# Graph attention and expert FFN on one core: the adjacency comparison moves from VectorE to GpSimd

**Profile.** How to read it: one execution, slowest core, us unless ns; L and a number is a source line. 1 busy time by engine, 2 the same in 40 slices (tenths; PEclk the granted TensorE clock), 3 DMA queues, 4 the chain that set the end, 5 groups by cost and what they waited for, 6 DMA issues and landing times. The chain is left out here.

```text
span 688.5 us, 17144 instructions
## 1 busy us (share of the span) xinstructions
PE 609.9 (89%) x4170; PEld 501.1 (73%) x4171; DVE 511.0 (74%) x2133; ACT 462.0 (67%) x972; POOL 405.7 (59%) x553
## 2 busy tenths in 40 slices
PE   3889999999999999999999750699999999999993
PEld 2667777777777777777777530598889889888993
DVE  4698999999999999999998635355555656555561
ACT  1569999999999999998999750445354444535450
POOL 5133767676767667676766445046556565555566
PEclk9999999999999999999999975799999999999998
DMA  5531212121312121212110002122223232232321
GB/s 142 139 91 49 77 53 88 50 91 50 90 52 90 53 87 54 85 57 82 59 53 30 20 28 79 48 62 75 80 66 83 70 81 72 66 84 64 80 56 31
DMA packets 66327, 47.61 MB, mean 69 GB/s; under 512 B 9144, under 2 KB 60856, under 8 KB 66259
## 3 DMA queue, kind: packets, MB, share of 16 engines
q1 hardware_dynamic: 56626, 29.15, 16.0%
q0 software_dynamic: 8480, 17.13, 7.8%
q10 hardware_dynamic: 1152, 0.54, 0.3%
HBM read 29.13 MB, written 18.17 MB: 69 GB/s over the span
## 5 line engine op out<-in xcount | busy, mean ns | idle before, releaser
L424 POOL DMA_INDIRECT rows<-rowb,desti x128 | 140.4, 1097 | 106.8 <-DVE desti L1095 75.6
L837 ACT ACTIVATE hT<-ps,b1f 128x512 f32<-128x512 f32 x136 | 93.4, 690 | 126.6 <-PE ps L571 125.6
L451 POOL DMA_INDIRECT out<-xb,desti x136 | 132.8, 977 | 49.3 <-issue 49.3
L689 PE MATMUL ps<-wd,hT 128*128 x1088 | 126.9, 275 | 0.0
L569 PE MATMUL ps<-xT_hi,w_hi 128*128 128x512 f32 x264 | 115.7, 438 | 9.7 <-ACT xT_hi L777 3.0
L689 PEld LDWEIGHTS ps<-wd,hT 128*128 128x128 f32 x1088 | 124.2, 192 | 0.1
L570 PE MATMUL ps<-xT_hi,w_lo 128*128 128x512 f32 x264 | 106.6, 404 | 0.0
L571 PE MATMUL ps<-xT_lo,w_hi 128*128 128x512 f32 x264 | 106.5, 403 | 0.0
L786 ACT ACTIVATE hT<-ps,b1f 128x512 f32<-128x512 f32 x128 | 81.3, 693 | 1.9 <-PE ps L571 1.5
L1192 DVE TENSOR_TENSOR xT_lo<-ps,xT_hi 128x512 fp32r<-128x512 f32 x34 | 23.5, 691 | 70.8 <-ACT xT_hi L828 56.3
L569 PEld LDWEIGHTS ps<-xT_hi,w_hi 128*128 128x128 f32 x264 | 50.9, 193 | 28.6 <-issue 11.3
(11 more groups left out here) (149 smaller groups left out, 1342.9 us busy)
## 6 DMA issues: line engine op xcount, KB each, us to landing
rowb<-rows SPq DMA_DIRECT2D x132, 66.0 KB
xb<-x SPq DMA_DIRECT2D x32, 256.0 KB, 2.9
adjb<-adj SPq DMA_DIRECT2D x32, 256.0 KB, 3.3
out<-xb,desti POOLq DMA_INDIRECT x136, 2.3
rows<-rowb,desti POOLq DMA_INDIRECT x128, 2.3
bd<-L_ffn_bd SPq DMA_DIRECT2D x1, 512.0 KB, 6.4
rows<-padrow ACTq DMA_DIRECT2D x4, 66.0 KB, 1.7
rows<-padrow SPq DMA_DIRECT2D x4, 66.0 KB, 2.1
```

The source lines that it names most:

```text
L424: nc.gpsimd.indirect_dma_start(rows[:, :], bass.IndirectOffsetOnAxis(desti[:, g.ring, b:b + 1], 0), rowb[:, g.ring, b, :], None, bounds_ch ...
L451: nc.gpsimd.indirect_dma_start(out_rows[:, :], bass.IndirectOffsetOnAxis(ctok[:, q.ring, b:b + 1], 0), cout[:, q.ring, b, :], None, bounds ...
L689: m = nc.tensor.matmul(bank(B_Y + q.two)[:, b, :], chT[:, q.two, h, b * P:(b + 1) * P], wd[:, bass.ds(w * (NCH * C) + h * C, C)], start=(h ...
L837: nc.scalar.activation(chT[:, q.two, h, :], ps[:, B_CHID + h, :], ACT.Gelu, bias=b1f[:, h:h + 1]).then_inc(C_["hid"], 1)
```

**Old kernel.**

| what | before |
| --- | --- |
| time, median of 3 runs | 688.82 us (688.27 to 690.43) |
| the profiled execution's own time | 690.29 us |
| its span in the profile | 688.5 us |
| busy share of the span: PE, DVE, ACT, POOL | 89%, 74%, 67%, 59% |
| busy in the 40 us from 220 to 260 us: PE, DVE, ACT, POOL | 38.52, 39.09, 37.67, 28.19 us |
| granted clock in that stretch | 1.00 |
| one slot, from one start of `fn` on DVE to the next | 250.74 to 262.33 us |
| first mask matmul of PE in the slot that starts there | 263.31 us |

**Computes.**

```python
def gnn(feat, adj, W, a_1, a_2, a_12, W_1, W_2):
    h = feat @ W
    logits = swapaxes(h @ a_1) + h @ a_2 + (h @ a_12) @ swapaxes(h)
    e = leaky_relu(logits, 0.2)
    e = where(adj > 0, e, -9e15)
    h_prime = softmax(e, axis=-1) @ feat
    return elu(feat @ W_1 + h_prime @ W_2)

def ffn(x, W1, b1, Wg, bg, Wd, bd):        # 8 experts, one per token
    H = gelu(x @ W1 + b1)
    probs = softmax(H @ Wg + bg)
    e = argmax(probs)
    return probs[e] * (H @ Wd[e] + bd[e])

x = x + gnn(layernorm(x), adj, ...)
x = x + ffn(layernorm(x), ...)
```

**Modification.** The comparison `adj <= 0`, int32 into bf16, leaves VectorE's slot and becomes the last operation of GpSimd's slot of the same number, for the same group (t-1), with the same waits: the adjacency has landed, and the logits of the group two before are done. The buffers and the waits of the other engines are as before.

```diff
@@ GpSimd's part
+            def mask(t):
+                g = back(t, 1, NG)
+                if g is None:
+                    return
+                hold(pool, landed(adj_in[g.two], g, 1), of(S["lg_ps"], g, 2))
+                nc.gpsimd.tensor_scalar(maskb[:, g.two], adjb[:, g.two], 0, None, ALU.is_le).then_inc(S["mask_ok"], 1)
...
                 minus_one(t)
                 number(t)
+                mask(t)
@@ VectorE's part
-            def d_mask(t):
-                g = back(t, 1, NG)
-                if g is None:
-                    return
-                plain(dve, landed(adj_in[g.two], g, 1))
-                after(dve, S["lg_ps"], g, 2)
-                V.tensor_scalar(maskb[:, g.two], adjb[:, g.two], 0, None, ALU.is_le).then_inc(S["mask_ok"], 1)
...
                 d_max(t)
                 d_gate(t, 2)
-                d_mask(t)
                 d_gate(t, 3)
```

**Effect.** New time over old: 1.0119, so slower.

The changed kernel takes 697.09 us (median of 4 runs, 696.34 to 698.32), against 688.67 us for the kernel before measured with it: ratio 1.0119, 95% interval 1.0095 to 1.0142. It is 8.4 us slower. Its profiled execution took 696.70 us, with a span of 694.9 us.

What follows compares the result with a forecast made beforehand. The prediction took a ring through VectorE and GpSimd, 11.6 us per slot, to bound the steady graph stage. +0.3 for `fn` less 0.05 credit gave +0.25 us per slot, over 30 slots +7.5 us: 696 us, range 686 to 706.

Steps and rivals of the forecast that it cites:

- the ring of VectorE and GpSimd: Steady graph stage: `desti` releases the sends, the inverse deviation follows, then `xn`, `fn` and next `desti`; slot 11.6 us.
- VectorE's time buys next to nothing: In front of `xn`: the 0.43 us per slot taken from VectorE turns nearly all into waiting for GpSimd.
- The credit: Gain per slot from VectorE's 0.43 us taken away in front of `xn`: at most 0.05 us.
- `fn` loses 0.3 us: VectorE's `fn`, running beside GpSimd's mask, was expected to lose 0.3 us per slot.
- The mask as long as GpSimd's other 128x512 operation, 0.62 us: On GpSimd before the sends: mask starts near 262.85, ends near 263.5 after 0.62 us; sends aren't late.
- The lateness held by the slack of TensorE and ScalarE: TensorE's mask matmul waits from 263.31 until about 263.6; its and ScalarE's slack, about half a microsecond each, should hold.
- The prediction's own worse case: Int32 comparison takes 0.9 us, or late logits reach `gs` through ScalarE: 0.5 us per slot, 704 us.
- The sum: Steady slots: +0.3 - 0.05 = +0.25 us per slot, over 30 slots +7.5 us: 696 us.
- The other side, that VectorE is the true limit (683 us): `fn` isn't held up, VectorE is the limit, 0.2 us per slot come back: 683 us; chance of faster 0.15.

**Why the prediction was right, and where its steps were off.**

The main cause of the measured loss, 688.67 to 697.09 us, is that the comparison takes 1.56 us on GpSimd, against 0.43 us on VectorE, at the end of GpSimd's slot. There it costs in two ways. It holds up one of VectorE's four `fn` operations, 634 ns instead of 340, on the ring of VectorE and GpSimd through `fn`, `desti`, the sends and `xn`. And it is ready too late for TensorE. The two were taken away one after the other: the mask made one slot earlier, at the same place, took the slot from 12.00 to 11.88 us; starting it, besides, only when `fn` is done took the slot from 11.88 to 11.58 us. So 0.12 us went with the lateness and 0.30 us with the hold, in this order. No run took away the hold and kept this lateness, so the shares may be others in the other order. With the comparison cut to a quarter, 0.54 us, at the same place, both costs vanished (slot 11.58 us, 687.45 us beside 692.03 us for the kernel before on that chip).

**VectorE's time buys next to nothing: right.** The prediction took the slot for a ring: VectorE's `desti`, the indices of a group's rows, releases GpSimd's sends, GpSimd's inverse deviation behind them releases VectorE's `xn`, and `fn` and the next `desti` follow. The comparison stood in front of the wait before `xn`. With the comparison left out of the kernel altogether, `xn` waited 0.27 us per slot for GpSimd, and the slot was 11.58 us against 11.64. The credit was put at 0.05 us at most; it is 0.06, and not as VectorE's time: in some slots VectorE's comparison had held up GpSimd's first step of the inverse deviation (0.69 us instead of 0.22), and these slots of 11.8 to 12.0 us are gone. VectorE was busy 39 of 40 us and was still not worth relieving.

**`fn` loses 0.3 us: right in size.** It went from 1.10 to 1.40 us. The forecast came from the same effect beside GpSimd's other 128x512 operation. But not each slot's 0.30 us is new: the kernel before had `fn` at 1.41 us in 8 of 24 slots.

**The mask as long as GpSimd's other 128x512 operation, 0.62 us: wrong.** That one is fp32 to fp32; the comparison, int32 to bf16, took 1.56 us, 2.5 times as long. The Trainium skill, in the GPSIMD Engine Reference, section 3.1, gives 769 ns, measured, for 512 elements as the best case of GpSimd's loop; this case's rows stand on both sides of it, 619 ns for the fp32 operation of 512 elements per partition and 1556 ns for the comparison. Whether a comparison of the full size that took 0.62 us would have held `fn` up, no run shows: the fp32 operation of that length did, the comparison of a quarter of the size, 0.54 us, left `fn` at 1.10 us. So the right 0.3 us came with a wrong length.

**The lateness held by the slack of TensorE and ScalarE: wrong.** The prediction let the mask be ready 0.3 us after TensorE wanted it, out of about half a microsecond of slack (before, TensorE waited 0.51 us per slot for VectorE's `pr`, ScalarE's relu 0.59 us for TensorE). With the mask at 1.56 us, TensorE waited 0.93 us for it, more than its slack, ScalarE's relu 1.08 us, and VectorE's `gs`, which needs ScalarE's exp, 0.64 us. Read on from there in the order of the instructions, `gs` and `fn` lead to the sends, and they to GpSimd's next mask but one, so this is a second ring, over two slots of 12.00 us. With three tiny operations in the mask's place on GpSimd, 1.77 us long, and TensorE waiting for them, `fn` took 1.11 us and the slot was 12.01 us: lateness of that size can do as much by itself. (This slot is a mean; most slots alternated between 12.26 and 11.74 us, a period of two.) The prediction's own worse case named both a longer comparison and this path, and put them at 704 us, with twice the loss. Both came true, and the loss was 0.36 us per slot and not 0.5: the costs didn't add up. My reading, which no run separates further, is that the two rings share `fn` and the longer sets the slot. An estimate from the slots above: without the hold the ring over two slots would be 24.00 less 0.30 us long, so 11.85 us per slot, still above 11.58.

**The sum.** Forecast were 0.25 us per slot over 30 slots, 7.5 us, so 696 us. Measured are 0.36 us over the 23 steady slots, 8.3 us, and 697.09 us. That the time came within about 1 us of the forecast is in part luck. The direction and the hold on `fn` were right; but the loss per slot was forecast too low, since the lateness was missing from the likeliest case, and the number of slots too high. Besides, the lateness alone might have made most of this loss, had `fn` not been held up.

**The other side, that VectorE is the true limit (683 us): refuted.** With the comparison left out of the kernel, the slot was only 0.06 us shorter and the median 691.17 us, beside 690.25 us for the kernel before.

**What to carry to other kernels.**

A full engine may still have its slack in front of a wait; ask which wait ends last behind the work you take away, before you pay for taking it away. When work moves to GpSimd, price it by rows with the same types in and out, and look at what VectorE runs beside it. An operation that a pipeline can afford one slot earlier should be made one slot earlier, and placed behind the VectorE operation that it would hold up: with both, this move cost nothing (0.9938 of the time before).

**What the runs showed of the hardware.**

GpSimd's comparison of 128x512 from int32 into bf16 takes 1.50 to 1.56 us; of 128x128, 0.54 us; its fp32 operation of 128x512, 0.62 us.

A VectorE `tensor_scalar` of 128x128 that starts 0.1 us behind a GpSimd operation of 1.56 us is held for 0.30 us only (634 ns instead of 340), and the next one, with GpSimd still at work, isn't held at all (336 ns). Starting just behind the fp32 operation of 0.62 us, the hold is about the same (653 ns instead of 335); just behind the 0.54 us comparison there is none (338 ns).

The other way round, GpSimd's `ve` of 128x4, which starts 0.05 us before VectorE's comparison of 128x512, takes 0.69 us instead of 0.22 (293.67 to 294.36): it ends 0.22 us, its own length, after the comparison (294.14).

The Trainium skill, in SBUF — State Buffer, section "Who interferes with whom", says that VectorE in its two-port modes contends with GpSimd for a shared port pair, and that whoever issues first has it for the whole instruction while the other fully blocks. That the two collide agrees with the trace, though no run here shows which mode either VectorE operation ran in. GpSimd's `ve` was held until VectorE's comparison had ended. But that GpSimd holds VectorE for the whole instruction doesn't agree, since `fn` would then have ended after 257.47 us, and it ended at 256.91. What decides whether there is a hold of 0.3 us or none stays open: both operations that held `fn` have 512 elements per partition and the one that didn't has 128, but no run changed the number of elements and the length in time apart from each other.
